# Issuing half of a transposed state's DRAM reads from ScalarE's queue

## What was changed

SyncE keeps the first two of the four reads of each unit. The other two are issued by ScalarE, after its last copy for the aggregation and ahead of the update gate's sigmoids; there ScalarE waits for the store to have landed and, in some units, for a residual addition (`y_ready`), as SyncE does. They count on a semaphore of their own (`hn_fetched`), so readers wait for two semaphores, each at half the count.

```diff
@@ -286,7 +287,7 @@
                 if residuals is not None:
 
                     sp.wait_ge(y_ready, residuals)
-                for j in range(Q):
+                for j in range(Q // 2):
                     sp.dma_start(landing[E * j:E * (j + 1), :, :], bounce_blocks[j]).then_inc(hn_sent, 16)
 
             def unit(i, k_unit, first_pair=False, last_pair=False):
@@ -661,7 +662,8 @@
                 if ended:
                     act.wait_ge(x_landed[parity], 16 * (pair + 1))
                 else:
-                    act.wait_ge(hn_sent, 16 * Q * u)
+                    act.wait_ge(hn_sent, 8 * Q * u)
+                    act.wait_ge(hn_fetched, 8 * Q * u)
 
             def first_nodes_head(whole):
                 nc.scalar.copy(rows_of(hn_head, slice(H11, H21 + 1)), node_rows(whole, 0, slice(0, C))
@@ -675,6 +677,15 @@
             def last_nodes_head(whole):
                 nc.scalar.copy(rows_of(hn_head, slice(H22, H22 + 1)), node_rows(whole, 1, slice(CH, C))
                                ).then_inc(hn_head_ready, 1)
+
+            def fetch(u, landing, residuals):
+
+                act.wait_ge(blocks_stored, 16 * u)
+                if residuals is not None:
+
+                    act.wait_ge(y_ready, residuals)
+                for j in range(Q // 2, Q):
+                    act.dma_start(landing[E * j:E * (j + 1), :, :], bounce_blocks[j]).then_inc(hn_fetched, 16)
 
             def gate(u, o):
 
@@ -726,6 +737,10 @@
                     square_head(u, 0, 0, 2)
                     square_head(u, 1, 1, 1)
                     square_head(u, 1, 0, 3)
+                if not very_first:
+                    first_pair = isinstance(i, int) and i == 0
+                    residuals = 2 * i - 1 if k_unit == 0 else 2 * i if k_unit == UNITS - 1 and not first_pair else None
+                    fetch(u, hn_ended if ended else hn, residuals)
                 for o in range(K):
                     gate(u, o)
                 if very_first:
@@ -910,7 +925,8 @@
 
             def hn_moved(u):
 
-                dve.wait_ge(hn_sent, 16 * Q * u)
+                dve.wait_ge(hn_sent, 8 * Q * u)
+                dve.wait_ge(hn_fetched, 8 * Q * u)
 
             def adjacency_rest(c):
                 dve.wait_ge(adj_head_ready, c + 1)
```

More of the change, by code:

```diff
@@ L186, in gated_graph_resnorm @@
         hn_sent = sem("hn_sent")
+        hn_fetched = sem("hn_fetched")
         blocks_stored = sem("blocks_stored")
```

## The computation

```python
for _ in range(3):
    a_in = jnp.einsum('nm,bmd->bnd', adj, h)        # a_out is the same: both matrices are adj
    av = jnp.concatenate([a_in, a_in], axis=-1)
    z = sigmoid(lin(av, w3) + lin(h, u3))           # update gate
    r = sigmoid(lin(av, w4) + lin(h, u3))           # reset gate
    hv = tanh(lin(av, w5) + lin(r * h, u5))         # candidate
    h = (1.0 - z) * h + z * hv
out = layernorm(x + h)
```

## Where the time went without the edit

| what | value |
|---|---|
| median of 3 runs | 923.88 us (923.03 to 924.03) |
| the profiled execution | 923.16 us, its span 921.4 us |
| granted TensorE clock | 0.998 |
| TensorE products, busy | 910.3 us (99%) |
| VectorE, busy | 789.0 us (86%) |
| ScalarE, busy | 526.5 us (57%) |
| DMA queue of all transfers | 25.2% of 16 engines' span |
| chain that ended last | TensorE 80%, VectorE 10%, DMA 6%, issue 2%, ScalarE 1% |
| reads into `hn` | 128 x 128 KB, 2.9 us each from issue to landing |

### Profiler output for the unedited kernel

How to read it: one execution, slowest core, us unless ns; L and a number is a source line. 1 busy time by engine, 2 the same in 40 slices (tenths; PEclk the granted TensorE clock), 3 DMA queues, 4 the chain that set the end, 5 groups by cost and what they waited for, 6 DMA issues and landing times.

```text
span 921.4 us, 15119 instructions
## 1 busy us (share of the span) xinstructions
PE 910.3 (99%) x4901; PEld 783.8 (85%) x4901; DVE 789.0 (86%) x1547; ACT 526.5 (57%) x996; POOL 27.4 (3%) x42
## 2 busy tenths in 40 slices
PE   8999999999999999999999999999999999999996
PEld 6888888888888888888888888888888888888885
DVE  7988789887898878988889888898888888888887
ACT  5555565555655565555655565556655565556554
POOL 0000000000000000000000000000000000000001
PEclk9999999999999999999999999999999999999999
DMA  6221212222123221232113412133122421221213
GB/s 228 92 92 65 73 46 92 92 94 91 46 91 108 96 68 46 91 121 84 68 46 114 134 49 68 51 127 118 46 68 69 138 89 46 91 69 46 70 46 115
DMA packets 44410, 77.95 MB, mean 85 GB/s; under 512 B 4832, under 2 KB 28896, under 8 KB 44384
## 3 DMA queue, kind: packets, MB, share of 16 engines
q1 hardware_dynamic: 44384, 77.62, 25.2%
HBM read 44.57 MB, written 33.03 MB: 84 GB/s over the span
## 4 chain that ended last, share of the span: by engine, by line
PE 80%; DVE 10%; DMA 6%; issue 2%; ACT 1%; SPq 1%; DVEq 0%; POOL 0%; POOLq 0%
PE ps_r L471 12%; PE ps_r L387 8%; PE ps_r L388 8%; PE ps_r L389 8%; PE ps_v L387 8%; PE ps_v L388 7%; PE ps_v L389 7%; PE ps_agg L426 6%; PE ps_agg L432 6%; PE ps_agg L428 6%; DMA hn<-bounce 3%; DMA bounce<-v 3%; DVE hn_rest L802 1%; DVE rh L1015 1%; DVE v L941 1%
## 5 line engine op out<-in xcount | busy, mean ns | idle before, releaser
L387 PE MATMUL ps_r<-a_head,w_head 128*128 128x512 f32 x384 | 149.4, 389 | 0.0
L389 PE MATMUL ps_r<-a_head,w_rest 128*128 128x512 f32 x384 | 149.4, 389 | 0.0
L388 PE MATMUL ps_r<-a_rest,w_head 128*128 128x512 f32 x384 | 149.4, 389 | 0.0
L426 PE MATMUL ps_agg<-adj_head,hn_head 128*128 128x256 f32 x552 | 147.5, 289 | 0.0
L428 PE MATMUL ps_agg<-adj_rest,hn_head 128*128 128x256 f32 x552 | 143.2, 281 | 0.0
L682 ACT ACTIVATE z<-ps_r,bias 128x512 f32<-128x512 f32 x96 | 66.2, 690 | 118.0 <-PE ps_r L389 118.0
L426 PEld LDWEIGHTS ps_agg<-adj_head,hn_head 128*128 128x128 f32 x552 | 103.9, 188 | 11.9 <-issue 3.0
L432 PE MATMUL ps_agg<-adj_head,hn_rest 128*128 128x256 f32 x552 | 110.8, 282 | 0.0
L428 PEld LDWEIGHTS ps_agg<-adj_rest,hn_head 128*128 128x128 f32 x552 | 104.7, 190 | 3.7
L631 ACT COPY rh<-ps_agg 128x256 f32<-128x256 f32 x138 | 51.5, 374 | 71.5 <-PE ps_agg L432 70.3
L736 ACT ACTIVATE r<-ps_r,bias 128x512 f32<-128x512 f32 x96 | 66.2, 690 | 38.8 <-PE ps_r L389 38.8
(11 more groups left out here) (132 smaller groups left out, 1903.4 us busy)
## 6 DMA issues: line engine op xcount, KB each, us to landing
bounce<-v SPq DMA_DIRECT2D x47, 512.0 KB, 2.6
hn<-bounce SPq DMA_DIRECT2D x128, 128.0 KB, 2.9
x_all<-in_x SPq DMA_DIRECT2D x16, 512.0 KB, 4.0
xt<-in_x_t SPq DMA_DIRECT2D x16, 512.0 KB, 4.9
hn_ended<-bounce SPq DMA_DIRECT2D x60, 128.0 KB, 2.9
out<-x_all SPq DMA_DIRECT2D x15, 512.0 KB, 3.4
x_all<-in_w_t SPq DMA_DIRECT2D x3, 512.0 KB, 8.0
x_all<-in_adj_t SPq DMA_DIRECT2D x4, 256.0 KB, 5.4
```

The costliest lines, as they stand in the source:

```text
L387: nc.tensor.matmul(acc, lhs_head, rhs_head, start=first, stop=False, skip_group_check=joins)
L388: nc.tensor.matmul(acc, lhs_head, rhs_rest, start=False, stop=False, skip_group_check=joins)
L389: return nc.tensor.matmul(acc, lhs_rest, rhs_head, start=False, stop=last, skip_group_check=joins)
L426: nc.tensor.matmul(acc, hn_head[:, h, c, :], adj_head[:, a, c, :], start=c == 0 and not joins, stop=False, skip_group_check=joins)
```

## Measured

Change in run time: +0.33%.

| what | before | after |
|---|---|---|
| median of 11 runs each | 923.73 us (922.35 to 925.87) | 926.66 us (925.71 to 927.68) |
| ratio, after to before | | 1.0033, 95% interval 1.0024 to 1.0042 |
| span of the profiled execution | 921.4 us | 923.8 us |
| granted TensorE clock | 0.998 | 0.998 |
| DMA queues, share of 16 engines' span | 25.2% (one queue) | 20.6% + 5.1% (two queues) |

What follows compares the result with a forecast made beforehand. The prediction took TensorE to bound almost all of the kernel, capping the gain at 4.1 us. Its sum was 923.9 - 2.5 + 1.3, about 922.7 us, range 919.8 to 926.5.

Steps and rivals of the forecast that it cites:

- 2.5 us gained by earlier reads: Reads into `hn`: the last transfer lands about 0.5 us sooner, taking away about 2.5 of 4.1 us of TensorE stalls.
- 1.3 us lost in the seven units: First units of later pairs: late sigmoid makes TensorE stall and wait, 1 to 1.4 us lost, entered as 1.3.
- the stall in the seven units: First unit of each later pair: TensorE stalls about 0.1 us, with waits perhaps 0.2 us, for the late sigmoid.
- the kernel is bound by TensorE: Whole kernel: TensorE busy 910.3 of 921.4 us; a faster read can only remove its few stalls for the reset state.
- in the usual unit ScalarE's issues fit into its idle time: Usual unit: ScalarE done issuing at 488.74, before the sigmoid starts at 489.41, so the issues are free.
- 132.44 + 0.69: First unit of a later pair: ScalarE free at 132.44 after its issues; the forecast ended the sigmoid at 133.15.
- The slip of the sigmoid: First unit of each later pair: ScalarE free at 132.44, not 131.78, so the first sigmoid slips 0.66 us.
- The slack: Same units: TensorE needs the first sigmoid only after the second half's products, 1.36 us after the first.
- the 0.86 us that two queues save in issue time: The four reads of a unit: two queues finish issuing 0.86 us sooner; the last transfer lands about 0.5 us sooner.
- 4.1 us of stalls: TensorE's stalls for the reset state, 3.5 + 0.6 us, taken as the cap on the gain.
- its 0.6 us: The smaller part of TensorE's stalls for the reset state, added to 3.5 us to give the cap.
- The forecast's strongest way to the other side: The seven units: an issue on ScalarE costs 0.8 us, sigmoid slips 1.4, TensorE stalls 0.8 each; about 927 us.

## Looking back

### Why the prediction was wrong

The main cause: the kernel went from 923.73 to 926.66 us because ScalarE issues two DMA reads ahead of the update gate's first sigmoid. In the first unit of each later pair, seven units in all, it can issue them only after the residual addition on VectorE. There the sigmoid comes 0.79 us later, TensorE waits for it, and the unit grows from 18.76 to 19.31 us (the last from 18.70 to 19.20), 3.76 us in all. With the reads of these seven units issued behind that sigmoid, on the same two queues, the kernel took 922.68 us against 923.20 before; with only these seven units changed it took 927.41. A third issue ahead of the sigmoid lengthened each of them by another 0.49 us.

The forecast was 922.7 us (919.8 to 926.5): 2.5 us gained by earlier reads, 1.3 us lost in the seven units. Measured were 926.66 us; in the profiled executions 1.31 us were gained and 3.76 lost. The step that failed is the stall in the seven units, put at 0.1 to 0.2 us each, where the trace shows 0.55. The gain was mis-sized too. Point by point:

- That the kernel is bound by TensorE, and that in the usual unit ScalarE's issues fit into its idle time, was right. In the middle of the run the sigmoid still waited only for TensorE (1.89 and 0.67 us), and with SyncE issuing all four reads again in the seven units alone the kernel took 923.07 us, the time of before.
- Where the loss would sit, and by which mechanism, was right: a late sigmoid in the seven units that wait for the residual addition. Its size was not. Small slips first: seven stalls of 0.1 to 0.2 us make 0.7 to 1.4 us and not 1 to 1.4, and 132.44 + 0.69 is 133.13 and not 133.15. Two terms were off, and two were left out.
  - The slip of the sigmoid was put at 0.66 us and was 0.79. The issues took the 0.85 us that was expected, but they began 0.03 us after the addition, and the sigmoid started 0.11 us after them.
  - The slack was counted up to the start of the second sigmoid, 1.36 us after the first, as if TensorE needed the first sigmoid only then. In the trace before, that is 133.14. But the second sigmoid starts only when the last product of its half has ended (132.71 + 0.39 = 133.10), while the reset gate's first product had begun at 132.94, 0.23 us after the start of the one ahead of it. So the slack from the first sigmoid's end, at 132.47, was 0.47 us and not 0.67. A slip of 0.79 less a slack of 0.47 leaves 0.32 us.
  - The two left out are the 0.05 us from the sigmoid's end to the product, and 0.11 us behind it: the next product came 0.34 us later where 0.23 is usual. That makes 0.48 of the 0.55 us; where the other 0.07 us arise was not followed.
- The gain was over-sized. The forecast took the 0.86 us that two queues save in issue time for 0.5 us of earlier landing, and from it 2.5 us for the kernel, out of 4.1 us of stalls. VectorE's wait for the reads fell by 0.27 us a unit. The 4.1 us counted twice: its 0.6 us are products held up in two of the seven places whose weight loads make up the 3.5 us, and all seven places lie before 215 or after 870 us. In the profiled execution the units outside the seven gave back 1.31 us. With the loss removed in either way, the ratio to the kernel before was 1.0000 (0.9991 to 1.0009) and 0.9998 (0.9989 to 1.0007), so any gain is under about 1 us. Why the data came so little sooner was not tested by itself; what the trace shows is that the DMA engines were busy at shares of 0.81 to 1.06 while the data flowed before the change and 0.88 to 1.18 after, and that a read on ScalarE's queue took 3.5 us to land where one had taken 2.9.
- The forecast's strongest way to the other side, an issue of 0.8 us on ScalarE and about 927 us, had the right place and nearly the right time, but that was luck: it came from issues twice as long and a stall of 0.8 us, while two issues took 0.85 us together and the stall was 0.55.

The Trainium skill, in DMA: Bandwidth & Descriptors, section Issuing engines are not separate DMA queues, says of several issuing engines that this "will only save the time on the sequencer it takes to initiate the DMA". The trace agrees: the issue was done in 0.85 instead of 1.73 us, and the sums that need the data started 0.08 us sooner in the unit shown.

### What to carry to other kernels

A DMA issue put on a computing engine is an instruction in that engine's order: with its waits it held up the sigmoid behind it here. So put it behind the work that a full engine is waiting for, here one sigmoid later. Count the slack from the end of the producer to the start of the consumer that needs it, and not to the next operation on the producer's engine (0.47 us here, not 0.67). Do so in every kind of unit, since one kind in six carried the whole loss. Before a second queue is opened, look whether the chain of work that ended last runs through the reads at all, and at the DMA engines' busy share in the very stretch: here the first held only up to about 214 us and near the end of the run, the second was already near 1, and the faster issue brought less than about 1 us.

### What the runs showed of the hardware

- Issue on ScalarE runs beside the arithmetic already begun: with the reads put between the two sigmoids, two issues ran from 131.07 to 131.92 while a sigmoid ran from 130.91 to 131.60. An instruction behind the issues waits for them: the sigmoid behind two issues started 0.11 us after they ended, behind three 0.13 us (133.17 after 133.04).
- An issue of a 128 KB read cost about as much on ScalarE (0.85 us for two, 1.33 us for three) as on SyncE (1.73 us for four).
- With half of the reads on ScalarE's queue, the 512 KB input loads on SyncE's queue took 4.8 us instead of 4.0 to land, and the kernel's time did not suffer from it: with the loss in the seven units removed they still took 4.7 to 4.8 us.
- After a wait for the sigmoid, TensorE's first product is recorded at 0.50 instead of 0.39 us and the next starts 0.34 us after it instead of 0.23, in each of the seven units, so that a wait of 0.37 us cost 0.48.
